# Subtracting each head's score maximum inside its key scores' PSUM bank instead of adding rows of maxima to the queries

## Chip, cores and metric

One Trainium2 chip, 8 cores, one batch element of (256, 128) on each. The metric is the device time in microseconds of the slowest core.

## What is computed

Two gated blocks after one another on each batch element, cut here to what matters:

```python
x = x + tanh(g_xattn[0]) * attention_0(layernorm(x), ctx)      # 16 heads of 8, image/text mask
x = x + tanh(g_ffn[0])   * fp6_linear(layernorm(x))             # blocks of 32, both sides quantised
x = x + tanh(g_xattn[1]) * attention_1(layernorm(x), ctx)      # 16 heads of 8, key bias, padding mask
x = x + tanh(g_ffn[1])   * experts(layernorm(x))                # 8 experts, top 2, then a layernorm
# attention: softmax(q k^T * scale + mask) v for each head, then the output projection
```

Softmax here subtracts each query's largest score before the exponential. The sum of exponentials comes out of the same matmul as the weighted values, by a column of ones in the values.

## The kernel before

**Data.** D = 128 and S = 256 fit a single tile each, so nothing is streamed: weights are loaded once, and every stage works on whole tiles. A matmul is exact enough because each operand is split into a rounded high part and a low part (`hi`, `lo`). The 16 heads stand in four columns t = 0..3 of `stacks_sb`, four heads i = 0..3 of a column at partitions 32i. Each head's 32 rows hold the high and low parts of its 8 dimensions, the mask rows, and one row (`ROW_MAX`, 24) for the maximum. A score matmul contracts 32 rows only, so the heads of a column use different row groups of TensorE.

**Both attentions** do the same for each head. `query_scores` (L336, matmuls L345 and, in layer 0, the causal part L350) puts queries on partitions and keys on columns into a bank of `QS`. VectorE's `maxima` (L790) reduces it to one maximum per query, written into column 32i+24 of `mxp`. When four heads of a column are done, `max_rows` on TensorE (L354, matmuls L358) multiplies `mxp` with a negated identity, which turns the four maxima into four rows of negated maxima; VectorE's `max_rows` (L802, add L805) adds them to the column of queries. Only then can `key_scores` (L361, matmuls L372 and L377) run: keys on partitions, queries on columns, into a bank of `KS`, and the maximum is already subtracted since the keys have a one in row 24. ScalarE takes the exponential (L634) into `P`, and `weigh` (L381, matmuls L392) multiplies `P` with the values of four heads, 8 matmuls, which the profile shows as 16 records. After two columns the result is copied (`pvs`), turned (L401) and divided by the sums (L832, L835 on VectorE).

**The order** on each engine is written out by hand in `attention`, once for TensorE, once for ScalarE and once for VectorE. The four banks of `QS` are a ring, shared by query scores and max rows (`IN_RING`, `FREED`), and each user waits for the semaphore count at which its bank was read. Three warming matmuls on zeros (L287) stand before the max rows of columns 1 and 2. In layer 0 `after` puts the stacking of columns 2 and 3 (L304, L309) between the query scores.

**Beside the attentions**, ScalarE makes the rounded high parts of the experts' weights in quarters of 1024 columns (`split_high`, `w1h` and `w2h`), three of them between the columns of layer 0 and two between those of layer 1; POOL makes the low parts (`low_part`, L1051), which need them. POOL also does the root of each layernorm (L1037) and `pq` of the fp6 steps (L1119). VectorE does the fp6 steps of the weight in pieces: six after the last maxima of layer 0 (up to L883), three (L887, L890, L894) after the first division, three after the second. The selection table `wsel` of the experts is loaded into `P` once layer 0 has left it.

## Time and profile before

| | |
|---|---|
| median of 3 runs | 119.94 us (119.86 to 120.82) |
| the profiled execution | 119.86 us, span 117.9 us on the slowest core (the others 113.4 to 116.1) |
| attention of layer 0, first query score to last weighing | 14.42 to 36.11 us |
| attention of layer 1, the same | 56.51 to 78.0 us |
| TensorE busy | 98.5 us, 84% of the span |
| VectorE, ScalarE, POOL busy | 72.7, 54.7, 46.3 us |
| mean granted TensorE clock | 0.797 of 2.4 GHz |

All times in rows are from the span's start. PE is TensorE's matmuls, PEld its weight loads, DVE VectorE, ACT ScalarE, POOL GpSimd, SP the queue that issues most DMAs. PEclk is the clock that TensorE was granted as a share of 2.4 GHz; it has two levels, 0.50 and 1.00, and a value between them is a mean over a stretch with both. A duration of a matmul includes its way through the array, so that matmuls overlap; a group of them is read from the first start to the last end. Idle time of an engine is put down to what ended it.

### The profile page before, as it was taken

The page shows a single profiled execution, that of the slowest core. Times are in us where ns is not written, and L with a number is a line of the kernel's source. Part 1 is how long each engine was busy: PE and PEld are TensorE (multiplying, and loading weights), DVE is VectorE, ACT ScalarE, POOL GpSimd, SP SyncE. Part 2 cuts the span into 40 slices and gives each one's busy share as a digit, 9 for nine tenths or more (in the row PEclk, how much of TensorE's full clock was granted, in tenths as well). Part 3 has the DMA queues.
Part 4 walks back from the last instruction along what each step waited for, and adds up shares of the span by engine and source line. Part 5 has one row for each costly group of instructions (what it writes and reads, how often), then busy time and mean ns, then how long its engine had stood idle before and what let it go on. Part 6 is the DMA issues. An engine that isn't in the chain of part 4 may idle for free.

```text
span 117.9 us, 2186 instructions; the slowest of 8 cores (113.4 to 117.9 us)
## 1 busy us (share of the span) xinstructions
PE 98.5 (84%) x768; PEld 80.8 (68%) x768; DVE 72.7 (62%) x225; ACT 54.7 (46%) x126; POOL 46.3 (39%) x68
## 2 busy tenths in 40 slices
PE   6949899999598883985599975988799999999750
PEld 6938789787475782862488453547599999999630
DVE  6633287555483796511685675214399949999862
ACT  0523353553941297321409297711279876667000
POOL 7538038999210142289950707000400013233330
PEclk9995875555557999555555599589999999999999
DMA  2893799971001000000000000000000000000001
GB/s 74 167 287 76 276 314 420 342 253 50 11 0 22 0 6 0 6 0 0 0 0 0 0 0 6 0 0 0 0 8 0 0 0 0 0 0 6 0 0 44
DMA packets 3388, 6.99 MB, mean 59 GB/s; under 512 B 785, under 2 KB 2066, under 8 KB 3250
## 3 DMA queue, kind: packets, MB, share of 16 engines
q1 hardware_dynamic: 3202, 6.67, 18.2%
q10 hardware_dynamic: 176, 0.18, 0.5%
q8 instruction: 6, 0.10, 0.3%
q14 instruction: 4, 0.03, 0.1%
HBM read 6.72 MB, written 0.13 MB: 58 GB/s over the span
## 4 chain that ended last, share of the span: by engine, by line
PE 60%; issue 14%; ACT 8%; DVE 6%; DMA 5%; POOL 3%; SPq 1%; POOLq 1%; DVEq 0%; ACTq 0%
PE QS L345 9%; PE W L392 6%; DMA wqo<-in_qo 5%; PE KS L372 3%; PE QS L464 3%; PE QS L470 3%; PE QS L467 3%; PE KS L487 3%; PE KS L287 3%; PE KS L298 3%; ACT w2h L611 2%; PE QS L358 2%; PE W L287 2%; PE KS L489 2%; PE KS L488 2%
## 5 line engine op out<-in xcount | busy, mean ns | idle before, releaser
L634 ACT ACTIVATE P<-KS 128x320 f32<-128x320 f32 (+1 forms) x30 | 13.7, 519 | 16.2 <-PE KS L372 8.2
L345 PE MATMUL QS<-stacks_sb 32*128 32x256 f32 (+1 forms) x64 | 14.9, 441 | 1.8 <-DVE mxp L799 1.0
L345 PEld LDWEIGHTS QS<-stacks_sb 32*128 32x128 f32 x64 | 10.8, 275 | 5.1 <-ACT stacks_sb L625 1.2
L956 DVE TENSOR_TENSOR stacks_sb<-P,stacks_sb 128x512 fp32r<-128x512 f32 x16 | 13.2, 822 | 0.5
L670 ACT ACTIVATE P<-QS,late 128x256 f32<-128x256 f32 x32 | 12.7, 493 | 0.0
L1051 POOL TENSOR_TENSOR w2l<-w2raw,w2h 128x1024 fp32r<-128x1024 f32 x4 | 9.4, 2350 | 7.9 <-ACT w2h L611 7.9
L372 PE MATMUL KS<-stacks_sb 32*128 32x256 f32 (+2 forms) x60 | 9.7, 416 | 3.1 <-DVE mxp L799 1.4
L287 PE MATMUL QS<-zeros 128*128 128x256 f32 x53 | 10.4, 360 | 1.2 <-DVE zeros L969 1.2
L392 PE MATMUL W<-P,vst 128*32 128x256 f32 (+2 forms) x128 | 11.2, 510 | 0.1
L799 DVE TENSOR_REDUCE mxp<-QS 128x2 fp32r<-128x512 f32 x16 | 10.1, 685 | 1.9 <-PE QS L345 1.9
L487 PE MATMUL KS<-stacks_sb,w2h 128*128 128x256 f32 x32 | 9.7, 304 | 0.7 <-DVE stacks_sb L956 0.7
L287 PEld LDWEIGHTS QS<-zeros 128*128 128x128 f32 x53 | 9.4, 264 | 1.2 <-DVE zeros L969 1.2
L372 PEld LDWEIGHTS KS<-stacks_sb 32*128 32x128 f32 x60 | 6.9, 274 | 4.2 <-DVE mxp L799 1.7
L1051 POOL TENSOR_TENSOR w1l<-w1raw,w1h 128x1024 fp32r<-128x1024 f32 x4 | 9.3, 2355 | 0.0
L464 PE MATMUL QS<-x3h,w1h 128*128 128x256 f32 x32 | 9.1, 283 | 0.0
L470 PE MATMUL QS<-x3l,w1h 128*128 128x256 f32 x32 | 9.0, 282 | 0.0
L467 PE MATMUL QS<-x3h,w1l 128*128 128x256 f32 x32 | 9.0, 280 | 0.0
L488 PE MATMUL KS<-stacks_sb,w2l 128*128 128x256 f32 x32 | 8.9, 279 | 0.0
L489 PE MATMUL KS<-stacks_sb,w2h 128*128 128x256 f32 x32 | 8.9, 279 | 0.0
L1150 POOL TENSOR_TENSOR w1raw<-w1raw 128x256 f32<-128x256 f32 x6 | 4.9, 811 | 9.9 <-DVE w1raw L965 9.8
L805 DVE TENSOR_TENSOR stacks_sb<-QS,stacks_sb 128x256 fp32r<-128x256 f32 x8 | 3.4, 425 | 8.5 <-PE QS L358 8.5
L287 PE MATMUL KS<-zeros 128*128 128x256 f32 x42 | 8.0, 341 | 0.0
(231 smaller groups left out, 235.9 us busy)
## 6 DMA issues: line engine op xcount, KB each, us to landing
w1raw<-in_w SPq DMA_DIRECT2D x4, 512.0 KB, 10.0
w2raw<-in_w SPq DMA_DIRECT2D x1, 2048.0 KB, 16.4
late<-in_late SPq DMA_DIRECT2D x1, 408.0 KB, 11.3
wkv<-in_kv SPq DMA_DIRECT2D x1, 320.0 KB, 10.9
wqo<-in_qo SPq DMA_DIRECT2D x1, 320.0 KB, 12.5
wqo<-in_qo SPq DMA_DIRECT2D x1, 256.0 KB, 6.4
wkv<-in_kv SPq DMA_DIRECT2D x1, 256.0 KB, 6.4
cin<-in_ctx ACTq DMA_DIRECT2D x1, 128.0 KB, 3.2
```

Of the source, the lines that this page charges most:

```text
L287: pe.matmul(dst, zeros[:, 0:128], zeros[:], start=start, stop=True, skip_group_check=True)
L345: last = pe.matmul(dst[:, at:at + nk], qs[l][r, t, qt * 128:qt * 128 + 128], ks[l][r, t, 0:nk], start=qt == 0, stop=True, skip_group_check ...
L372: last = pe.matmul(dst[:, b:e], ks[l][r, t, kt * 128:kt * 128 + 128], qs[l][r, t, a:z], start=kt == 0, stop=True, skip_group_check=True)
L392: last = pe.matmul(WV[t // 2][32 * i:32 * i + 32, a:z], vst[l][:, kt, NT * i + t], P[:, t % 2, i, b:e], start=(kt == 0 and t % 2 == 0), st ...
L464: pe.matmul(dst, w1h[:, w], x3h[:], start=True, stop=False)
L467: pe.matmul(dst, w1l[:, w], x3h[:], start=False, stop=False)
L470: pe.matmul(dst, w1h[:, w], x3l[:], start=False, stop=True).then_inc(s["h_ps"], 1)
L487: pe.matmul(dst, w2h[:, w], hh[:, e % 2, f], start=f == 0, stop=False)
L634: act.activation(P[:, t % 2, i, 0:cols], key_bank(n)[:, 0:cols], ACT.Exp, scale=SCALE).then_inc(s["exp_sb"], 1)
L670: act.activation(hr[:, e % 2, f], QS[:, 2 * (e % 2) + f // 2, (f % 2) * S:(f % 2) * S + S], ACT.Relu, bias=c("b1")[:, k:k + 1]).then_inc(s ...
L956: dve.tensor_tensor(hl[:, e % 2, f], hr[:, e % 2, f], hh[:, e % 2, f].bitcast(F32), ALU.subtract).then_inc(s["hl_sb"], 1)
L1051: pool.tensor_tensor(dst[:, h * n:h * n + n], src[:, h * n:h * n + n], hi[:, h * n:h * n + n].bitcast(F32), ALU.subtract).then_inc(s[signa ...
```

## The change

A head's maximum is no longer a row of the queries. `maximum` on VectorE writes it into a column of `row_max`. `key_scores` leaves its bank open, and `less_max` adds two more matmuls to it, one for each half of the queries: the weights are the maxima column, read 128 times, and the moving operand is a negated identity (`minus_eyes`), so that each key's row gets the negated maxima. These use all 128 rows; in layer 0 they are 128 and 192 columns wide, in layer 1 256. Query scores have three banks of `QS`, key scores the fourth and the three of `KS`. The order goes by pairs of heads, and `weigh` is issued in halves (kt). The warming matmuls inside the attentions are gone. The last head's exponential is in two parts.

The splits of the experts' weights leave the attentions of ScalarE: one stands behind each, the others in the stage between. POOL makes the high part of the first quarter of w1 itself and its low part right after `pq` of the weight; three low parts of w1 and all four of w2 follow the lny root. `wsel` is loaded with the other weights, into columns 384 to 511 of `P`, which layer 0 leaves alone.

```diff
-WARM = {'load': 22, 'x': 3, 'split': 6, 'rows': ({1: 3, 2: 3}, {1: 3, 2: 3}), 'weighed': 2, 'on': (3, 3), 'fp6': 20, 'lny': 12, 'lnz': 17, 'x3': 3, 'last': 2}
+WARM = {'load': 22, 'x': 3, 'split': 6, 'weighed': 2, 'on': (3, 3), 'fp6': 20, 'lny': 12, 'lnz': 17, 'x3': 3, 'last': 2}
...
-        neg_eye = sb("neg_eye", [128, 128], F32R)
+        minus_eyes = sb("minus_eyes", [128, 3 * 128], F32R)
...
-        mxp = sb("mxp", [128, 2, NT, 128], F32R)
+        row_max = sb("row_max", [128, 2, 2, H], F32R)
...
-        wsel_raw = P[0:2 * E, 0, 0:2].rearrange("p i n -> p (i n)")
+        wsel_raw = P[0:2 * E, :, :, 384:512].rearrange("p t i n -> p (t i) n")
...
+        def query_bank(n):
+
+            return QS[:, n % 3]
...
-            return KS[:, n % 3] if n < NKEYS - 1 else ring((NT - 1, 3))
+            return (QS[:, 3], KS[:, 2], KS[:, 0], KS[:, 1])[n % 4]
+
+        def counts(l, n):
+
+            return H * l + n + 1
...
+                    ("router_w_in", wrT[:], w_router), ("wsel_in", wsel_raw, wsel_in.rearrange("p (e n) -> p e n", e=E)), ("w2_in", w2raw[:], w2)):
                 sp.dma_start(dst, src).then_inc(s[name], 16)
-            sp.wait_ge(s["weighed_ps"], NT)
-            sp.dma_start(wsel_raw, wsel_in).then_inc(s["wsel_in"], 16)
...
-            def query_scores(l, t, i):
...
+            def query_scores(l, n):
+
+                t, i = n // NT, n % NT
...
-                free_bank(l, (t, i))
-                r, dst, at = slice(32 * i, 32 * i + 32), ring((t, i)), 0
+                if n >= 3:
+                    pe.wait_ge(s["max_sb"], counts(l, n - 3))
+                r, dst, at = slice(32 * i, 32 * i + 32), query_bank(n), 0
...
-            def max_rows(l, t):
-
-                pe.wait_ge(s["ring_free"], 20 * l + frees((t, 3)))
-                for qt in range(2):
-                    last = pe.matmul(half(ring(("rows", t)), qt), mxp[:, qt, t], neg_eye[:], start=True, stop=True)
-                last.then_inc(s["maxrow_ps"], 1)
-
-            def key_scores(l, t, i):
-
...
-                if 3 <= n < NKEYS - 1:
-                    pe.wait_ge(s["exp_sb"], 16 * l + n - 2)
...
+            def key_scores(l, n):
+
+                t, i = n // NT, n % NT
+                if n >= 4:
+                    pe.wait_ge(s["exp_sb"], (H + 1) * l + n - 3)
...
+            def less_max(l, n):
+
+                pe.wait_ge(s["max_sb"], counts(l, n))
+                dst = key_bank(n)
+                for qt in range(2):
+                    w = row_max[:, l, qt, n:n + 1].to_broadcast([128, 128])
+                    if l == 1:
+                        to = dst.rearrange("p (k q) -> p k q", k=2)[:, :, qt * 128:qt * 128 + 128]
+                        of = minus_eyes[:].rearrange("p (k q) -> p k q", k=2)[:, :, 0:128]
+                    elif qt == 0:
+                        to, of = dst[:, 0:128], minus_eyes[:, 0:128]
+                    else:
+                        to, of = dst[:, 128:320], minus_eyes[:, 128:320]
+                    last = pe.matmul(to, w, of, start=False, stop=True, skip_group_check=True)
                 last.then_inc(s["kscores_ps"], 1)
...
+            def weigh(l, t, kt):
+
+                if kt == 0:
+                    pe.wait_ge(s["exp_sb"], (H + 1) * l + NT * t + 4)
...
+                elif t == NT - 1:
+                    pe.wait_ge(s["exp_sb"], (H + 1) * (l + 1))
+                (a, z), (b, e) = q_range(l, kt), columns_of(l, kt)
+                for i in range(4):
+                    last = pe.matmul(WV[t // 2][32 * i:32 * i + 32, a:z], vst[l][:, kt, NT * i + t], P[:, t % 2, i, b:e],
+                                     start=(kt == 0 and t % 2 == 0), stop=(kt == 1 and t % 2 == 1), skip_group_check=True)
+                if kt == 1:
                     last.then_inc(s["weighed_ps"], 1)
...
-                for t in range(NT):
-                    if t in (1, 2):
-                        keep_warm(WARM["rows"][l][t], WV[t // 2], start=t == 1)
-                    max_rows(l, t)
-                    if t == 0:
-                        after(1)
-                    elif t + 1 < NT:
-                        weigh(l, t - 1)
-                    if t + 1 < NT:
-                        query_scores(l, t + 1, 3)
-                    for i in range(3):
-                        key_scores(l, t, i)
-                    if t + 2 < NT:
-                        query_scores(l, t + 2, 0)
-                        query_scores(l, t + 2, 1)
-                    key_scores(l, t, 3)
-                    if t + 2 < NT:
-                        query_scores(l, t + 2, 2)
+            def attention(l, between):
+
+                for n in range(3):
+                    query_scores(l, n)
+                key_scores(l, 0)
+                between()
+                less_max(l, 0)
+                for p in range(H // 2):
+                    for n in (2 * p + 3, 2 * p + 4):
+                        if n < H:
+                            query_scores(l, n)
+                    for n in (2 * p + 1, 2 * p + 2):
+                        if n < H:
+                            key_scores(l, n)
+                    less_max(l, 2 * p + 1)
+                    if p >= 2:
+                        weigh(l, p // 2 - 1, p % 2)
+                    if p < H // 2 - 1:
+                        less_max(l, 2 * p + 2)
                 turn_weighted(l, 0)
-                weigh(l, NT - 2)
-                for pair in ((0, 1), (2, 3)):
-                    weigh(l, NT - 1, pair)
+                for kt in range(2):
+                    weigh(l, NT - 1, kt)
                 keep_warm(WARM["weighed"], KS[:, 2, 0:S])
...
                     dst, w = QS[:, 2 * (e % 2) + f // 2, (f % 2) * S:(f % 2) * S + S], slice((FB * e + f) * 128, (FB * e + f + 1) * 128)
                     if e * FB + f == 0:
                         pe.wait_ge(s["x3h_sb"], 1)
-                        pe.wait_ge(s["w1h_sb"], 4)
+                        pe.wait_ge(s["first_w1h_sb"], 1)
+                        pe.wait_ge(s["w1h_sb"], 3)
...
-                ones = {("k", 0): eye_r[:, ROW_MAX:ROW_MAX + 1], ("k", 1): eye_r[:, ROW_MAX:ROW_MAX + 1], ("q", 0): None, ("q", 1): two_ones[:]}[kind, l]
                 act.wait_ge(s[f"{kind}{l}_ps"], t + 1)
                 dst = (ks if kind == "k" else qs)[l][:, t]
-                ins = (act.activation(dst, STACK[kind, l][t], ACT.Copy) if ones is None else
-                       act.activation(dst, STACK[kind, l][t], ACT.Identity, bias=ones))
+                ins = (act.activation(dst, STACK[kind, l][t], ACT.Identity, bias=two_ones[:]) if (kind, l) == ("q", 1) else
+                       act.activation(dst, STACK[kind, l][t], ACT.Copy))
                 ins.then_inc(s[f"{kind}{l}_act_sb"], 1)
...
+                last = columns_of(l, 1)[1]
+                for a, z in (columns_of(l, 0), columns_of(l, 1)) if n == H - 1 else ((0, last),):
+                    act.activation(P[:, t % 2, i, a:z], key_bank(n)[:, a:z], ACT.Exp, scale=SCALE).then_inc(s["exp_sb"], 1)
...
             def attention(l):
                 for t in range(NT):
+                    if t == 3:
+                        copy(pvs[:, 0], WV[0], "weighed_ps", 4 * l + 2, "pvs_sb")
                     for i in range(4):
                         exp_head(l, t, i)
-                        if (t, i) == (2, 2):
-                            copy(pvs[:, 0], WV[0], "weighed_ps", 4 * l + 2, "pvs_sb")
-                    if l == 0 and t < 3:
-                        split_high(w1h, w1raw, t, "w1_in", "w1h_sb")
-                    elif l == 1 and t < 2:
-                        split_high(w2h, w2raw, 2 + t, "w2_in", "w2h_sb")
                 copy(pvs[:, 1], WV[1], "weighed_ps", 4 * l + 4, "pvs_sb")
+                if l == 0:
+                    split_high(w1h, w1raw, 1, "w1_in", "w1h_sb")
+                else:
+                    split_high(w2h, w2raw, 3, "w2_in", "w2h_sb")
                 copy(onT[:], QS[:, 2, 0:S], "onT_ps", l + 1, "onT_sb")
...
             copy(wdT[:], QS[:, 2, 0:128], "wdT_ps", 1, "wdT_sb")
-            split_high(w1h, w1raw, 3, "w1_in", "w1h_sb")
-            copy(wsel[:], wsel_raw, "wsel_in", 16, "wsel_sb")
-            for k in (0, 1):
-                split_high(w2h, w2raw, k, "w2_in", "w2h_sb")
+            for k in (2, 3):
+                split_high(w1h, w1raw, k, "w1_in", "w1h_sb")
+            split_high(w2h, w2raw, 0, "w2_in", "w2h_sb")
             copy(xdT[:], KS[:, 0, 0:S], "xdT_ps", 1, "xdT_sb")
+            split_high(w2h, w2raw, 1, "w2_in", "w2h_sb")
+            copy(wsel[:].rearrange("p (e n) -> p e n", e=E), wsel_raw, "wsel_in", 16, "wsel_sb")
             for t in range(NT):
                 stack_column("k", 1, t)
+            split_high(w2h, w2raw, 2, "w2_in", "w2h_sb")
             copy(xnT[1][:], W[:, 0:S], "lnyT_ps", 1, "lnyT_sb")
             high_part("q", 1)
...
-            def maxima(l, t, i):
-
...
+            def maximum(l, n):
+
+                dve.wait_ge(s["qscores_ps"], counts(l, n))
+                src = query_bank(n)
...
                 if l == 0:
-                    n = n_keys(0, 0)
-                    dve.tensor_reduce(mxp[:, 0, t, to:to + 1], src[:, 0:n], AX, ALU.max)
-                    last = dve.tensor_reduce(mxp[:, 1, t, to:to + 1], src[:, n:n + S], AX, ALU.max)
+                    k = n_keys(0, 0)
+                    dve.tensor_reduce(row_max[:, 0, 0, n:n + 1], src[:, 0:k], AX, ALU.max)
+                    last = dve.tensor_reduce(row_max[:, 0, 1, n:n + 1], src[:, k:k + S], AX, ALU.max)
                 else:
-                    last = dve.tensor_reduce(mxp[:, :, t, to], src.rearrange("p (q k) -> p q k", q=2), AX, ALU.max)
-                last.then_inc(s["ring_free"], 1)
-
-            def max_rows(l, t):
-
-                dve.wait_ge(s["maxrow_ps"], 4 * l + t + 1)
-                dve.tensor_tensor(qs[l][:, t], ring(("rows", t))[:, 0:S], qs[l][:, t].bitcast(F32), ALU.add).then_inc(s["ring_free"], 1)
+                    last = dve.tensor_reduce(row_max[:, 1, :, n], src.rearrange("p (q k) -> p q k", q=2), AX, ALU.max)
+                last.then_inc(s["max_sb"], 1)
...
-                dve.wait_ge(s["mxp_set"], 1)
-                if l == 1:
-                    dve.wait_ge(s["maxrow_ps"], NT)
-                for i in range(4):
-                    maxima(l, 0, i)
-                for t in range(NT):
-                    if t + 1 < NT:
-                        maxima(l, t + 1, 0)
-                    max_rows(l, t)
-                    if t + 1 < NT:
-                        for i in (1, 2, 3):
-                            maxima(l, t + 1, i)
+                for n in range(H):
+                    maximum(l, n)
...
-            pool.tensor_scalar(neg_eye[:], ident, -1.0, None, ALU.mult).then_inc(s["rounded"], 1)
+            for a, w in ((0, 128), (128, 64), (192, 128)):
+                pool.tensor_scalar(minus_eyes[:, a:a + w], ident[:, 0:w], -1.0, None, ALU.mult).then_inc(s["rounded"], 1)
...
             scaled(gbo[1], c("bo")[:, 128:256], 2)
             scaled(ggam, c("gamma"), 3)
             scaled(gbet, c("beta"), 3)
-            for h in (0, 1):
-                low_part(w1l, w1raw, w1h, h, "w1h_sb", "w1l_sb")
-
...
             scaled_powers(0, "wdq_sb")
+            n = E * FB * 128 // 4
+            pool.wait_ge(s["w1_in0"], 16)
+            pool.tensor_copy(w1h[:, 0:n], w1raw[:, 0:n]).then_inc(s["first_w1h_sb"], 1)
+            low_part(w1l, w1raw, w1h, 0, "first_w1h_sb", 1, "w1l_sb")
...
             with_bias(r2, x2, gbo[1], 5, "r2_sb")
-            for h in (2, 3):
-                low_part(w1l, w1raw, w1h, h, "w1h_sb", "w1l_sb")
+            for h in (1, 2, 3):
+                low_part(w1l, w1raw, w1h, h, "w1h_sb", h, "w1l_sb")
             for h in range(4):
                 if h == 3:
                     pool.wait_ge(s["q1_ps"], NT)
-                low_part(w2l, w2raw, w2h, h, "w2h_sb", "w2l_sb")
+                low_part(w2l, w2raw, w2h, h, "w2h_sb", h + 1, "w2l_sb")
```

TensorE's order in layer 1, of before: from the max rows of the first column to the query scores behind those of the second. L345 are query scores, L358 max rows, L372 key scores, L287 warming matmuls, L392 the weighing; `KS`, `QS` and `W` are PSUM.

```order
L358 MATMUL QS<-neg_eye,mxp 128x128 x2
L345 MATMUL QS<-stacks_sb 128x256 x2
L372 MATMUL KS<-stacks_sb 128x256 x6
L345 MATMUL QS<-stacks_sb 128x256 x4
L372 MATMUL KS<-stacks_sb 128x256 x2
L345 MATMUL QS<-stacks_sb 128x256 x2
L287 MATMUL W<-zeros 128x256 x3
L358 MATMUL QS<-neg_eye,mxp 128x128 x2
L392 MATMUL W<-P,vst 32x256 x8
```

TensorE's order in layer 1, of the changed kernel: one pair of heads with the first half of a weighing, and the next up to its second half. L330 are query scores, L354 key scores, L375 the subtraction of `less_max`, L392 the weighing.

```order
L330 MATMUL QS<-stacks_sb 128x256 x4
L354 MATMUL KS<-stacks_sb 128x256 x4
L375 MATMUL KS<-minus_eyes,row_max 128x2x128 x2
L392 MATMUL W<-P,vst 32x256 x4
L375 MATMUL KS<-minus_eyes,row_max 128x2x128 x2
L330 MATMUL QS<-stacks_sb 128x256 x4
L354 MATMUL KS<-stacks_sb 128x256 x2
L354 MATMUL QS<-stacks_sb 128x256 x2
L375 MATMUL KS<-minus_eyes,row_max 128x2x128 x2
L392 MATMUL W<-P,vst 32x256 x4
```

A column of four heads had one crossing to VectorE and back for all four; a pair now has a subtraction of its own for each head, and the weighing stands in halves between the two.

POOL's order in the changed kernel, from the last bias of layer 0 to the last low part. L1092 is `pq`, L1098 the high part of the first quarter, L1026 low parts, L1012 roots, L1021 biases.

```order
L1016 TENSOR_SCALAR gbet<-late,gate 128x128
L1092 TENSOR_TENSOR pq<-eb,scl 128x128 [waits wdq_sb_eb]
L1098 CAST w1h<-w1raw 128x1024 [waits w1_in0]
L1026 TENSOR_TENSOR w1l<-w1raw,w1h 128x1024 [waits first_w1h_sb]
L1012 TENSOR_TENSOR rstd_lnf<-veps_lnf,halfs 128x2 [waits lnf_veps]
...
L1012 TENSOR_TENSOR rstd_lny<-veps_lny,halfs 128x2 [waits lny_veps]
L1021 TENSOR_TENSOR r<-x,gbo 128x256 [waits scaled,lny_sb]
L1026 TENSOR_TENSOR w1l<-w1raw,w1h 128x1024 [waits w1h_sb] x3
L1026 TENSOR_TENSOR w2l<-w2raw,w2h 128x1024 [waits w2h_sb] x3
L1026 TENSOR_TENSOR w2l<-w2raw,w2h 128x1024 [waits w2h_sb,q1_ps]
```

Before, two low parts of w1 stood ahead of `pq`, and nothing between it and the lnf root; two instead of three low parts of w1 followed lny.

## Rows read from the trace of the kernel before

**Rows 1.** Windows by granted clock; columns: us, PE, PEld, DVE, ACT, POOL busy, PEclk, DMA share, GB/s
```profile
16.30:36.30 20.00, 18.78 (x192) 14.73 (x192) 12.22 (x46) 10.17 (x25) 13.36 (x19) 0.50 0.52 181
46.80:67.20 20.40, 17.22 (x105) 12.84 (x107) 10.57 (x24) 6.71 (x14) 12.56 (x7) 0.50 0.00 1
67.40:74.20 6.80, 4.77 (x54) 3.14 (x48) 4.03 (x7) 5.67 (x11) 2.61 (x2) 0.99 0.01 2
```

**Rows 2.** Waits of the page: who waited for whom, us, times, longest
```profile
DVE stacks_sb L805 <- PE QS L358: 8.5, 8, 1.6
```

**Rows 3.** Chain that ended last, in order of time: start us, us, what
```profile
22.18 0.32 PE QS L358 x2
22.50 1.23 PE W L392 x16
...
36.11 0.67 PE KS L287 x2
...
57.44 0.70 DVE mxp L799
...
60.17 0.62 PE QS L358 x2
...
63.67 0.94 PE W L287 x3
...
64.93 1.87 PE W L392 x16
```

**Rows 4.** Timeline of TensorE: start us, us, engine, line, operation, shapes, count
```profile
15.88 0.27 PE L309 MATMUL KS<-w2l,spread_to 32*128 32x256 f32 x1
...
48.93 2.93 PE L287 MATMUL KS<-zeros 128*128 128x256 f32 x12
...
61.30 0.87 PE L372 MATMUL KS<-stacks_sb 32*128 32x256 f32 x6
...
62.00 1.08 PE L345 MATMUL QS<-stacks_sb 32*128 32x256 f32 x3
...
69.67 1.07 PE L392 MATMUL W<-P,vst 128*32 128x256 f32 x16
```

**Rows 5.** Timeline of VectorE and ScalarE, layer 1
```profile
61.17 2.48 DVE L799 TENSOR_REDUCE mxp<-QS 128x2 fp32r<-128x512 f32 x4
...
62.13 2.14 ACT L634 ACTIVATE P<-KS 128x512 f32<-128x512 f32 x4 [4.86 <-PE KS L372]
```

**Rows 6.** Timeline of VectorE and POOL, end of layer 0
```profile
31.65 0.42 DVE L805 TENSOR_TENSOR stacks_sb<-QS,stacks_sb 128x256 fp32r<-128x256 f32 x1 [1.46 <-PE QS L358]
...
33.89 0.40 POOL L1119 TENSOR_TENSOR pq<-eb,scl 128x128 f32<-128x128 f32 x1 [3.81 <-DVE eb L883]
...
37.12 0.26 DVE L832 RECIPROCAL rsum<-QS 128x16 f32<-128x16 f32 x1 [1.83 <-PE QS L401]
```

**Rows 7.** Single lines (ns min/median/max, starts), a group with mean ns, POOL's timeline
```profile
L956 DVE TENSOR_TENSOR stacks_sb<-P,stacks_sb x16: 691/693/1119, 89.1 to 110.4; 128x512 fp32r<-128x512 f32 x16
...
L890 DVE TENSOR_TENSOR yq<-yq,ib x3: 279/293/482, 34.7 to 43.6; 128x128 f32<-128x128 f32 x3
...
L1051 POOL TENSOR_TENSOR w2l<-w2raw,w2h x4: 2342/2349/2362, 55.8 to 70.7; 128x1024 fp32r<-128x1024 f32 x4
...
L1069 POOL CAST rows<-rows_raw 128x768 fp32r<-128x768 f32 x1 | 0.8, 824 | 2.4 <-DMA rows_raw<-in_rows 2.4
...
42.96 0.94 POOL L1119 TENSOR_TENSOR pq<-eb,scl 128x128 f32<-128x128 f32 x2 [1.13 <-DVE eb L883]
```

**Rows 8.** Timeline, end of layer 1's attention
```profile
78.16 0.39 ACT L611 ACTIVATE pvs<-W 128x256 f32<-128x256 f32 x1 [2.21 <-PE W L392]
...
80.14 0.38 ACT L611 ACTIVATE onT<-QS 128x256 f32<-128x256 f32 x1 [1.60 <-PE QS L440]
...
82.43 0.17 DVE L744 TENSOR_SCALAR veps_lnz<-mv_lnz 128x2 f32<-128x2 f32 x1
```

97 lines of the change are left out of this document (29 added, 68 removed).

## The prediction

> **What bounds the kernel now.** I read the granted clock by stage first, then the chain of waits in order of time, then the timeline of both attentions, then single lines.
>
> The stages [rows 1]: TensorE is busy 18.78 of 20.00 us in the attention of layer 0, and the granted clock there is 0.50, that is 1.2 GHz. It is 0.50 again up to 67.2, and 0.99 (2.4 GHz) only for the last part of layer 1's attention, after a stretch with three warming matmuls, a pair of max rows and sixteen weighing records in a row (63.67 to 66.8). In the first stretch VectorE is busy 61% and POOL 67%, ScalarE 51%, and POOL's work is not what attention waits for. So attention is bound by TensorE at half clock, and by the hand-over in each group of four heads: VectorE sat idle 8.5 us over 8 groups until the negated maxima had been turned into rows (L358), before L805 could add them to the queries [rows 2]; key scores and exponentials come behind that.
>
> The chain [rows 3] shows the group's price at 1.2 GHz: three warming matmuls 0.94, two max-row matmuls behind them 0.32 (0.62 where TensorE had waited), sixteen weighing records 1.87 in layer 1 and 1.23 in layer 0. Layer 0's attention leaves TensorE at 36.11, layer 1's at 78.16, where the last copy of weighted values starts [rows 8].
>
> **What goes and what comes.** Per layer four pairs of max rows, six warming matmuls and four adds on VectorE go. In their place each of the 16 heads gets two full-height matmuls (L375 of the changed kernel), of 128+192 columns in layer 0 and 256+256 in layer 1: 64 matmuls more against 16+12 fewer. Nothing now forces a group of four to wait: head n waits for its own maximum only. The order is by pairs of heads: two query scores, two key scores (four heads, hence four different row groups), one subtraction, half a weighing, one subtraction.
>
> Prices at 1.2 GHz. *Scores:* six matmuls of three row groups started at 61.30 and the next group at 62.00 [rows 4], so they run side by side; with the first load in it that is 0.7, and for the eight of a pair in a running stream I take 0.5. *Subtraction:* the warming matmuls are full-height and 256 columns wide, and 12 take 2.93 [rows 4], 0.24 each: layer 1 pays 4 x 0.24 = 0.95 a pair. For layer 0 the max rows give 0.32 for 256 columns [rows 3], so 0.37 for 320 and 0.74 a pair. *Half a weighing:* 0.94 and 0.62. A loaded pair is then 0.50+0.95+0.94 = 2.4 us in layer 1 and 0.50+0.74+0.62 = 1.86 in layer 0; without weighing (pairs 0 and 1) 1.45 and 1.24.
>
> Can others follow? In layer 1 VectorE does four maxima in 2.48 and ScalarE four exponentials in 2.14 [rows 5], 1.25 and 1.1 us a pair; in layer 0 both have 384 and 320 columns instead of 512, so they are no slower. At these rates TensorE sets the pace at 1.2 GHz and VectorE nearly does at 2.4, where sixteen weighing records took 1.07 [rows 4] and a loaded pair's work is half: 1.2 to 1.35 us.
>
> In that full-height price the weight loads are hidden: 12 loads and 12 matmuls fit into 2.93 us [rows 4]. The Trainium skill (TensorE: Matmul & The Clock Gate, section The mechanism) says that a load overlaps a running matmul only where row groups differ; by that each of the 64 would pay its own load, on that page's 128 columns at 1.2 GHz an estimate of 0.107 us each, 6.8 us in all. The trace disagrees for a run of full-height matmuls, and the sum goes by the trace.
>
> *Layer 0, all at 1.2 GHz:* the last columns are stacked on TensorE at 16.15 [rows 4], the two bare pairs take 2.5, six loaded ones 11.2, the turn of the first half 0.6, the last weighing 1.23: 31.7 instead of 36.11, a gain of 4.4. Each loaded pair at full clock saves 0.7, the tail 0.9; with three such pairs the gain is 7.4. *Layer 1:* the first maximum ends at 58.14 [rows 3], the first subtraction by 58.8, bare pairs 2.9, loaded 14.4, turn 0.6, last weighing 1.87: 78.6, which is 0.4 **later** than 78.16. A loaded pair at full clock saves 1.05, the tail 1.1: two such pairs gain 2.8, four 4.9, all six 7.0.
>
> So the clock decides. It came back in layer 1 where full-height work (warming, rows, weighing) filled the engine from 63.67 to 66.80 [rows 3], and in the changed stream about three quarters of a loaded pair (1.89 of 2.4 us; 1.36 of 1.86 in layer 0) is full-height, with no idle time between. I take it to come back part way in both: 5.5 us for layer 0 (between 4.4 and 7.4) and 4.5 for layer 1 (between -0.4 and 7.0, near the case of four pairs).
>
> **What is moved beside it.** ScalarE: the w1h and w2h splits leave the middle of the attentions (they stood where it idled) and one, about 1.05, follows the last copy. In layer 1 that copy ends at 78.55, the split would end at 79.6, and onT's copy is not due until 80.14: hidden, 0.5 to spare. Then POOL's last low part (2.35) runs to about 82.0, and the lnz root, which follows it, is due at 82.60 [rows 8]: hidden, with 0.6 to spare; if the chain shortens or the split slips past that, the rest is paid one for one. After layer 0 three splits instead of four copies stand ahead of xdT's copy, worth nothing, since that copy starts when its input is there. Key columns copied without a bias save 0.1 on the way into layer 0. SP issues wsel earlier into unused columns: nothing waited for it.
>
> POOL in layer 0 is the one that can hurt. After `pq` it now casts a quarter of w1 (768 columns took 824 ns, so 1.1) and subtracts 1024 columns (2.35) [rows 7]: POOL is taken for 3.45 us just when VectorE does the second half of the weight's fp6 steps, between the two normalisations. Does that matter? L956 took 693 ns in the middle and once 1119; L890 279 to 293 and once 482, the last starting at 43.6, inside POOL's two `pq` from 42.96 to 43.90 [rows 7]: an elementwise VectorE operation waits there until POOL's is over. The Trainium skill (SBUF — State Buffer, section Who interferes with whom) names this: a VectorE instruction with two SBUF inputs is blocked for the whole of a GpSimd one that reads SBUF; the trace agrees in those rows, but shows it against operations of 0.4 to 0.8 us only.
> In time: `pq` started at 33.89, 1.8 after VectorE's last add ended (32.07), and the second reciprocal at 37.12 [rows 6]. With the last maximum over at m, `pq` runs to m+2.3, the cast to m+3.4, the low part to m+5.8. The first reciprocal comes near m+2.2, behind a subtraction (0.4), half a weighing (0.6), the turn (0.6) and three hand-overs of 0.2; `ib` (L887) and `yq` (L890), after it and its products, come at m+2.8, so they hang behind POOL. The second reciprocal, due near m+4.3 (the turn's end at m+2.0, weighing 1.23, copy 0.5, turn 0.6), starts near m+6.4. That is 2.1 us at most and nothing at least (if both fit ahead of it); I take 1.5.
>
> **The sum.** 5.5 + 4.5 + 0.1 - 1.5 = 8.6 us off the profiled execution's 119.86 us (span 117.9, 1.96 around it): 111.3. That execution is 0.08 under the median of 119.94, so the forecast stands for the median as well.
>
> **Rivals.**
> *A, the clock stays at 1.2 GHz in both attentions.* For it: it stayed there through all of layer 0, three warming matmuls per group notwithstanding [rows 1]. Against: less of that time was full-height. 4.4 - 0.4 + 0.1 - 2.1 = 2.0 off: 117.9 us.
> *B, the clock is back early in both and nothing on VectorE is held up.* 7.4 + 7.0 + 0.1 = 14.5 off: 105.4 us. VectorE's 1.25 us a pair and the one-pair run-in make it the floor.
> *C, slower: a full-height matmul needs all four row groups, so the scores before and after it no longer run side by side.* Place: the eight score matmuls of a pair. One after the other they take 8 x 0.24 = 1.9 instead of 0.5; two at a time 0.95, 0.45 more on 16 pairs, 7.2 us. At 1.2 GHz (case A) this gives 125.1, and it decides from 0.13 us a pair on (2.0 over 16). For it: every pair has two such barriers, before there was one in four heads. Against: the scores that began at 61.30 overlap although the full-height max rows of 60.17 were just ahead of them [rows 3, 4].
> *D, the change does not shorten what ends last:* layer 0 gains 4.4, layer 1 loses 0.4, and the hold-ups of POOL (2.1 in layer 0, up to 1 at lnz) and a lower clock behind attention eat the rest: 119 us.
>
> **How the numbers follow.** Forecast 0.62, A 0.14, B 0.14, C 0.05, D 0.05. The forecast is the first one's 111.3. The range leaves out C, D and the ends of A and B: 106.5 to 117.0. About 1% is what a measurement of this kernel tells from no change: faster by more takes the forecast, A (1.7%) and B, 0.90; within 1% is D, 0.05; slower is C, 0.05.
>
> **What would show it.** Right: no idle of VectorE behind max rows, the pairs in layer 1 each 2.2 to 2.6 us apart at clock 0.50 and 1.2 to 1.5 at 1.00, the clock back at 1.00 inside both attentions, layer 0's weighing over near 30.5 and layer 1's attention (first score to last weighing, 21.65 before) at about 17; `yq` or `ib` of the weight stretched to 1 us or more behind POOL's cast or low part, the second reciprocal late by 1 to 2 us; lnz's root starting right behind its input. Wrong: clock 0.50 up to the last weighing in both (A); scores of a pair taking 0.9 us or more (C); a VectorE pace of a pair over 1.5 us at full clock, or TensorE waiting for exponentials; fp6 steps of usual length (my 1.5 is then too much); POOL's last low part ending behind lnz's input.

## The result, and the profile after

The changed kernel takes 128.85 us, median of 12 executions (127.04 to 132.03), beside 120.55 (119.57 to 121.47) for the kernel before: ratio 1.063, 95% interval 1.056 to 1.070. It is slower; the forecast was 111.3 and its range ended at 117.0. In some executions of either kernel one core or die runs at a lower clock and ends later than the others, as core 3 does in the profiled one (129.9 us), so ratios leave such executions out and the rows below are of core 1 (span 124.3 us).

First where it went. I cut each core's timeline at the first query score and at the last copy of weighted values of each attention; medians of the eight cores, us:

| | layer 0's attention | between | layer 1's attention | behind it | span |
|---|---|---|---|---|---|
| before | 21.8 | 20.3 | 21.5 | 39.8 | 115.5 |
| after | 24.9 | 20.2 | 27.2 | 40.2 | 125.1 |

So 3.1 and 5.7 us were lost inside the attentions, and nearly nothing outside. The windows over the two, after; columns as in [rows 1]:

```profile
11.80:36.65 24.85, 24.84 (x239) 17.76 (x239) 11.90 (x44) 9.02 (x24) 11.80 (x19) 0.54 0.58 197
56.85:84.05 27.20, 26.84 (x163) 15.15 (x163) 10.93 (x19) 10.56 (x22) 8.66 (x4) 0.50 0.00 1
```

TensorE is busy nearly without a gap (24.84 of 24.85 us and 26.84 of 27.20). Its granted clock is 0.50 from 13.8 us to the end of layer 0's attention and through all of layer 1's; only between the two is it at 1.00, from 37.7 to 47.9. The stretch at 0.99 inside layer 1's attention of [rows 1] has no counterpart. Everybody else waits for TensorE; from the groups by line of VectorE, ScalarE and TensorE's loads (busy us, mean ns | idle before them):

```profile
L790 DVE TENSOR_REDUCE row_max<-QS 128x2 fp32r<-128x512 f32 x16 | 10.3, 687 | 10.2 <-PE QS L330 10.2
L624 ACT ACTIVATE P<-KS 128x320 f32<-128x320 f32 (+4 forms) x26 | 12.4, 490 | 21.9 <-PE KS L375 21.9
...
L375 PEld LDWEIGHTS KS<-minus_eyes,row_max 128*128 128x128 f32 x48 | 11.9, 313 | 6.7 <-issue 3.2
```

The wait for max rows of [rows 2] is gone, as planned; the waits that replace it are longer. TensorE's timeline gives the prices, one loaded pair of layer 1:

```profile
62.94 0.58 PE L330 MATMUL QS<-stacks_sb 32*128 32x256 f32 x2
62.95 0.58 PE L354 MATMUL KS<-stacks_sb 32*128 32x256 f32 x2
63.32 0.42 PE L330 MATMUL QS<-stacks_sb 32*128 32x256 f32 x2
63.33 0.42 PE L354 MATMUL KS<-stacks_sb 32*128 32x256 f32 x2
63.68 0.80 PE L375 MATMUL KS<-minus_eyes,row_max 128*128 128x256 f32 x2
64.40 1.08 PE L392 MATMUL W<-P,vst 128*32 128x256 f32 x8
65.42 0.80 PE L375 MATMUL KS<-minus_eyes,row_max 128*128 128x256 f32 x2
66.14 0.58 PE L330 MATMUL QS<-stacks_sb 32*128 32x256 f32 x2
```

Read starts against starts, since ends overlap. Scores 62.94 to 63.68, 0.74; a head's subtraction 63.68 to 64.40, 0.72; half a weighing 1.02; the second subtraction 0.72; in all 3.20 us a pair, where I had 2.4. In layer 0:

```profile
21.05 0.48 PE L330 MATMUL QS<-stacks_sb 32*128 32x128 f32 x2
...
21.57 0.27 PE L359 MATMUL KS<-eye,causal 32*128 32x64 bf16 x1
...
21.92 0.74 PE L375 MATMUL KS<-minus_eyes,row_max 128*128 128x128 f32 x2
22.59 0.66 PE L392 MATMUL W<-P,vst 128*32 128x128 f32 x8
23.18 0.74 PE L375 MATMUL QS<-minus_eyes,row_max 128*128 128x128 f32 x2
23.85 0.48 PE L330 MATMUL QS<-stacks_sb 32*128 32x128 f32 x2
```

Scores 0.87, of which 0.35 begin with the first of eight causal matmuls (21.57 to 21.92), subtractions 0.67 each, half a weighing 0.59 (the next one 0.80): 2.8 to 3.0 a pair, where I had 1.86. VectorE's fp6 steps between the two normalisations, which I had hanging behind POOL for 1.5 us:

```profile
36.03 0.93 DVE L863 TENSOR_SCALAR ib<-eb 128x128 int32<-128x128 int32 x1
36.99 0.29 DVE L866 TENSOR_TENSOR yq<-yq,ib 128x128 f32<-128x128 f32 x1
37.82 0.26 DVE L808 RECIPROCAL rsum<-QS 128x16 f32<-128x16 f32 x1 [0.27 <-PE QS L401]
```

`ib` is stretched, but the second reciprocal still waits for TensorE behind it.

### The profile page after: what moved, and what is told of

Read it like the earlier page. It is cut to its first block, busy times and chain, and to the rows that moved or that the text cites. A ratio compares the mean times of both kernels' runs of the same rounds, so it can differ in the third digit from the quotient of the medians.

```text
span 129.9 us, 2226 instructions; the slowest of 8 cores (123.0 to 129.9 us)
## 1 busy us (share of the span) xinstructions
PE 114.0 (88%) x804; PEld 87.6 (67%) x804; DVE 69.7 (54%) x216; ACT 55.6 (43%) x127; POOL 47.9 (37%) x71
## 4 chain that ended last, share of the span: by engine, by line
PE 71%; DVE 8%; DMA 6%; issue 5%; POOL 3%; ACT 2%; SPq 1%; POOLq 1%; DVEq 0%
PE KS L375 12%; PE W L392 10%; PE QS L330 8%; DMA wkv<-in_kv 6%; PE QS L375 4%; PE QS L458 3%; PE QS L464 3%; PE KS L481 3%; PE QS L461 3%; PE KS L277 3%; PE KS L483 2%; PE KS L482 2%; PE KS L299 2%; PE KS L288 2%; POOL w2l L1026 2%
## 5 line engine op out<-in xcount | busy, mean ns | idle before, releaser
L624 ACT ACTIVATE P<-KS 128x320 f32<-128x320 f32 (+4 forms) x26 | 12.4, 490 | 22.0 <-PE KS L375 22.0
L375 PE MATMUL KS<-minus_eyes,row_max 128*128 128x256 f32 (+2 forms) x48 | 17.8, 480 | 0.0
L1026 POOL TENSOR_TENSOR w2l<-w2raw,w2h 128x1024 fp32r<-128x1024 f32 x4 | 9.3, 2356 | 20.0 <-ACT w2h L601 20.0
L375 PEld LDWEIGHTS KS<-minus_eyes,row_max 128*128 128x128 f32 x48 | 11.9, 313 | 6.7 <-issue 3.2
L790 DVE TENSOR_REDUCE row_max<-QS 128x2 fp32r<-128x512 f32 x16 | 10.3, 687 | 10.2 <-PE QS L330 10.2
L392 PE MATMUL W<-P,vst 128*32 128x256 f32 (+2 forms) x128 | 14.3, 555 | 0.0
L330 PE MATMUL QS<-stacks_sb 32*128 32x256 f32 (+1 forms) x64 | 12.8, 494 | 0.5 <-DVE stacks_sb L778 0.5
L354 PE MATMUL KS<-stacks_sb 32*128 32x256 f32 (+2 forms) x48 | 11.9, 467 | 0.0
L787 DVE TENSOR_REDUCE row_max<-QS 128x1 fp32r<-128x128 f32 x16 | 4.6, 285 | 12.3 <-PE QS L335 12.3
L330 PEld LDWEIGHTS QS<-stacks_sb 32*128 32x128 f32 x64 | 8.1, 307 | 3.8 <-issue 2.8
L1026 POOL TENSOR_TENSOR w1l<-w1raw,w1h 128x1024 fp32r<-128x1024 f32 x4 | 9.3, 2349 | 0.1
L277 PE MATMUL KS<-zeros 128*128 128x256 f32 x42 | 8.9, 365 | 0.0
## 6 DMA issues: line engine op xcount, KB each, us to landing
wkv<-in_kv SPq DMA_DIRECT2D x1, 320.0 KB, 13.5
wqo<-in_qo SPq DMA_DIRECT2D x1, 320.0 KB, 14.2
```

The costliest lines, as they stand in the source:

```text
L277: pe.matmul(dst, zeros[:, 0:128], zeros[:], start=start, stop=True, skip_group_check=True)
L330: last = pe.matmul(dst[:, at:at + nk], qs[l][r, t, qt * 128:qt * 128 + 128], ks[l][r, t, 0:nk], start=qt == 0, stop=True, skip_group_check ...
L375: last = pe.matmul(to, w, of, start=False, stop=True, skip_group_check=True)
L392: last = pe.matmul(WV[t // 2][32 * i:32 * i + 32, a:z], vst[l][:, kt, NT * i + t], P[:, t % 2, i, b:e], start=(kt == 0 and t % 2 == 0), st ...
L624: act.activation(P[:, t % 2, i, a:z], key_bank(n)[:, a:z], ACT.Exp, scale=SCALE).then_inc(s["exp_sb"], 1)
L1026: pool.tensor_tensor(dst[:, h * n:h * n + n], src[:, h * n:h * n + n], hi[:, h * n:h * n + n].bitcast(F32), ALU.subtract).then_inc(s[signa ...
```

## The experiments

The theory formed on this result was that the subtraction costs far more than its columns, because each one stands between matmuls of other heights: a first load that hides behind nothing, and a drain, in which the array empties before the next kind of work starts (theory S). Its rivals were the columns alone (C; not the prediction's rival C), and the clock as a thing of its own (K). All stage lengths are cut as above, medians of the eight cores of one execution; "before" is what ran beside each.

### 1. No subtraction

```diff
-                for qt in range(2):
...
-                    last = pe.matmul(to, w, of, start=False, stop=True, skip_group_check=True)
-                last.then_inc(s["kscores_ps"], 1)
+                final[n].then_inc(s["kscores_ps"], 1)
```

> The changed kernel without the 64 matmuls of L375: each key-score bank goes to the exponential as it is, so the outputs leave the maxima out; TensorE still waits for every maximum. Theory S (each subtraction costs its columns and two switches between quarter-height and full-height work, 0.67 us a head in layer 0 and 0.72 in layer 1): 32 heads give about 22 us back, less what VectorE's pace of 1.25 us a pair then takes: 106 to 110 us, clock 0.50 in both attentions. Rival C (only the columns cost, 0.37 and 0.48 a head): at most 13.6 us back, 115 or more. Rival K (full-height work is what the clock falls for): the granted clock comes back to 1.00 inside the attentions.

110.36 us (before 120.85; ratio 0.922, 0.893 to 0.952), just above S's range. Layer 0's attention 15.5, layer 1's 17.6: 9.4 and 9.6 us less than in the changed kernel. That is 0.59 a head, more than C's 0.37 and 0.48. The stage between them grew by 1.5 us (21.7), with the clock at 1.00 for 6.8 us there instead of 10.2 (core 1). Rival K's reading falls for most cores: on six of eight the clock is 0.50 here as well to the last weighing of layer 1. On cores 0 and 3 it came back inside that attention, at 61.3 and 56.7, and their layer 1 took 14.7 and 14.2. A pair of layer 1 in the timeline:

```profile
56.28 0.58 PE L330 MATMUL QS<-stacks_sb 32*128 32x256 f32 x2
...
57.03 1.08 PE L384 MATMUL W<-P,vst 128*32 128x256 f32 x8
58.04 0.58 PE L330 MATMUL QS<-stacks_sb 32*128 32x256 f32 x2
```

The scores take 0.75 here as well, with no subtraction near them. So my 0.5 was too low by itself, and not through the subtraction.

### 2. and 3. Few columns, and few rows

```diff
+                    to, of = (to[..., 0:16], of[..., 0:16])
                     last = pe.matmul(to, w, of, start=False, stop=True, skip_group_check=True)
```
```diff
+                    r = slice(32 * (n % NT), 32 * (n % NT) + 32)
+                    last = pe.matmul(to, w[r], of[r], start=False, stop=True, skip_group_check=True)
```

> The changed kernel with L375's two matmuls cut to 16 columns each block (16, 16 in layer 0; 2 x 16 each in layer 1): the same loads, waits and switches, nearly nothing streamed; most maxima are left out. Theory S: the columns are 0.27 us a head of layer 0 (320 at 1.2 GHz) and 0.43 of layer 1 (512), the rest stays: 16 x 0.24 + 16 x 0.37 = 9.8 us back, about 119, and 9 us or more above the kernel without subtraction. Rival C: within 3 us of the kernel without subtraction.

> The changed kernel with L375 contracting only the 32 rows of its head's own row group, all columns as before; three quarters of each maximum are left out. Theory S (a full-height matmul is a barrier between work of quarter height): no barrier is left, so scores, subtractions and weighing of different row groups overlap and loads hide: 8 us back or more, 121 or less, with an L375 record costing under 0.45 us a head. Rival C (what costs is the columns, whatever their height): within 2 us of the changed kernel.

Narrow: 123.87 us (ratio 1.030, 0.999 to 1.061), attentions 22.9 and 24.7. It is 13.5 us above the kernel without subtraction, so S holds and C falls. The gain on the changed kernel was 5 us, half of what I expected. The timeline shows why:

```profile
67.69 0.61 PE L376 MATMUL KS<-minus_eyes,row_max 128*128 128x32 f32 x2
68.23 1.08 PE L393 MATMUL W<-P,vst 128*32 128x256 f32 x8
69.24 0.61 PE L376 MATMUL KS<-minus_eyes,row_max 128*128 128x32 f32 x2
69.78 0.58 PE L330 MATMUL QS<-stacks_sb 32*128 32x256 f32 x2
```

Two matmuls of 32 columns take 0.54 us, two of 256 took 0.72. Three quarters of the price are not columns.

One row group: 117.37 us (ratio 0.981, 0.959 to 1.004), attentions 20.2 and 20.5, the clock 0.50 through layer 1's and for most of layer 0's. The same columns and as many loads, but 4.6 and 6.7 us less. Subtractions now start side by side with scores:

```profile
65.52 0.58 PE L376 MATMUL KS<-minus_eyes,row_max 32*128 32x256 f32 x1
65.53 0.58 PE L330 MATMUL QS<-stacks_sb 32*128 32x256 f32 x1
65.54 0.58 PE L354 MATMUL KS<-stacks_sb 32*128 32x256 f32 x1
```

S holds.

### 4. and 7. Fewer switches

```diff
                     less_max(l, 2 * p + 1)
-                    if p >= 2:
-                        weigh(l, p // 2 - 1, p % 2)
                     if p < H // 2 - 1:
                         less_max(l, 2 * p + 2)
+                    if p >= 2:
+                        weigh(l, p // 2 - 1, p % 2)
```
and for the seventh
```diff
-                    if p >= 2:
-                        weigh(l, p // 2 - 1, p % 2)
...
+                    if p >= 2 and p % 2 == 0:
+                        for kt in range(2):
+                            weigh(l, p // 2 - 1, kt)
```

> The changed kernel with the two subtractions of a pair one behind the other, ahead of the half weighing, so each loaded pair has three switches between kinds of work instead of four. Theory S: a subtraction right behind another costs 0.43 to 0.5 us instead of 0.72: 12 loaded pairs give 2.7 to 3.5 us, about 125.5. Rival V: the second maximum of the pair is not there yet, TensorE waits for VectorE, and the time stays within 1 us or rises.

> The changed kernel with the two subtractions of a pair together, as in the paired one, and weighing whole, sixteen matmuls in every second pair, so two pairs have five switches instead of six. Theory S: 6 switches fewer over both layers, 0.25 to 0.3 each, 1.5 to 2 us under the paired one: about 118. Rival V (a pair without weighing is too short for VectorE or the exponentials, TensorE waits there): the same as the paired one or slower.

Paired: 119.67 us (ratio 1.005, 0.987 to 1.023), three times the gain expected. Layer 0, at 0.50 as before, is 23.6 instead of 24.9: 0.2 for each of six pairs, the switch. Layer 1 is 20.6 instead of 27.2:

```profile
65.90 0.58 PE L330 MATMUL QS<-stacks_sb 32*128 32x256 f32 x2
...
66.64 0.80 PE L375 MATMUL KS<-minus_eyes,row_max 128*128 128x256 f32 x2
67.23 0.63 PE L375 MATMUL QS<-minus_eyes,row_max 128*128 128x256 f32 x2
67.79 1.08 PE L392 MATMUL W<-P,vst 128*32 128x256 f32 x8
68.80 0.58 PE L330 MATMUL QS<-stacks_sb 32*128 32x256 f32 x2
...
72.75 0.64 PE L392 MATMUL W<-P,vst 128*32 128x256 f32 x8
73.32 0.38 PE L330 MATMUL QS<-stacks_sb 32*128 32x256 f32 x1
```

Two subtractions take 1.15 instead of 1.44, a pair 2.90 instead of 3.20: 1.8 us for six pairs. The other 4.8 are the clock, which is back at 1.00 from 71.5 on core 1 (half a weighing 0.57 instead of 1.01). The stage between is 18.9 instead of 20.2, with the clock at 1.00 for 13.0 us there instead of 10.2 (core 1). With whole weighings 118.14 us (ratio 0.988, 0.966 to 1.010), attentions 23.0 and 19.2, as S expected.

### 5. and 10. What was moved beside it

The fifth is the kernel before with the moves alone; the tenth takes the one on POOL back, in the paired kernel with whole weighings.

```diff
             scaled_powers(0, "wdq_sb")
...
-            pool.tensor_copy(w1h[:, 0:n], w1raw[:, 0:n]).then_inc(s["first_w1h_sb"], 1)
-            low_part(w1l, w1raw, w1h, 0, "first_w1h_sb", 1, "w1l_sb")
...
             with_bias(r2, x2, gbo[1], 5, "r2_sb")
...
+            pool.tensor_copy(w1h[:, 0:n], w1raw[:, 0:n]).then_inc(s["first_w1h_sb"], 1)
+            low_part(w1l, w1raw, w1h, 0, "first_w1h_sb", 1, "w1l_sb")
```

> The kernel before, its attention untouched, with only what was moved beside it: w1's first high part cast on POOL with its low part behind `pq` in layer 0, ScalarE's other splits behind the last copy of each attention and ahead of and behind xdT's. Theory M (the moves are hidden): within 0.5% of the kernel before, 120 to 121. Rival P (what I had priced, POOL's cast and low part against VectorE's `ib` and `yq`, up to 2.1 us, and a later lnz): 1 to 3 us slower.

> The paired kernel with whole weighings, with POOL's cast and low part of w1's first quarter put behind r2, away from VectorE's fp6 steps between the two normalisations. Theory P (POOL holds VectorE's `ib` or `yq`: 0.93 us instead of 0.22 in the changed kernel, 0.86 and 2.49 where the moves stood alone): 0.3 to 1 us less than without the edit, `ib` at 0.22 and `yq` at 0.29. Rival H (all of it hidden, as the second reciprocal followed TensorE's turn directly in the changed kernel): no change within 0.3.

The moves alone: 121.75 us (121.13 to 124.29, 4 executions) beside 119.9 (117.71 to 122.46, 13), too few for an interval, and inside P's range. P's mechanism is there:

```profile
32.41 1.04 POOL L1125 CAST w1h<-w1raw 128x1024 fp32r<-128x1024 f32 x1
33.52 2.38 POOL L1054 TENSOR_TENSOR w1l<-w1raw,w1h 128x1024 fp32r<-128x1024 f32 x1
```
```profile
32.66 0.86 DVE L890 TENSOR_SCALAR ib<-eb 128x128 int32<-128x128 int32 x1
33.55 2.49 DVE L893 TENSOR_TENSOR yq<-yq,ib 128x128 f32<-128x128 f32 x1
36.22 0.25 DVE L835 RECIPROCAL rsum<-QS 128x16 f32<-128x16 f32 x1
```

0.22 and 0.29 us of work last 0.86 and 2.49, each until POOL's operation is over (`ib` has one tensor input and is held like `yq` with two), and from the last copy of weighted values to onT's it takes 2.90 us (34.38 to 37.28) instead of the 1.98 of the kernel before: 0.9. In the changed kernel the same stretch took 2.23 (36.65 to 38.88), 0.25 more, since TensorE's last weighing is late there. Layer 1's attention is longer as well (23.4 instead of 21.5), by the clock: it came back at 65.1 on core 0, which took 21.5 as before, at 70.1 to 72.3 on five cores, and on two only behind its end (24.2 and 24.5). With the cast moved away `ib` and `yq` are at 0.22 and 0.29 again (33.74 and 33.99 on core 1), yet the kernel measured 119.55 us (ratio 1.006, 0.997 to 1.016) against 0.988 (0.966 to 1.010) without that edit, with equal stages (23.0, 18.9, 19.2, 40.0). No gain to be seen, which is H's side; the intervals are too wide to rule out P's 0.3 us.

### 6. and 8. The clock

```diff
-                    last = pe.matmul(to, w, of, start=False, stop=True, skip_group_check=True)
+                    pe.matmul(to, w, of, start=False, stop=True, skip_group_check=True)
+                for to in ((dst[:, 0:256], dst[:, 256:512]) if l == 1 else (dst[:, 0:128], dst[:, 128:320])):
+                    last = pe.matmul(to, zeros[:, 0:128], zeros[:, 0:to.shape[-1]], start=False, stop=True, skip_group_check=True)
```
and, in the kernel before,
```diff
-                    if t in (1, 2):
-                        keep_warm(WARM["rows"][l][t], WV[t // 2], start=t == 1)
```

> The changed kernel with two more full-height matmuls of zeros behind each head's subtraction, as many columns again, so that nothing computed changes. By the prices at 1.2 GHz alone (a full-height pair right behind a full-height pair took 0.43 us of 512 columns, 0.27 of 320) this adds 16 x 0.43 + 16 x 0.27 = 11 us: about 139. Theory K (the clock falls and comes back by how much the engine streams, and the switches leave it too little): the granted clock comes back to 1.00 inside an attention and the time is well under 139, 128 to 134. Rival N (it makes no difference to the clock): 137 or more and 0.50 up to the last weighing.

> The kernel before without the three warming matmuls ahead of the second and third pair of max rows in each attention (12 in all, 0.94 us for three at 1.2 GHz). If they bring the clock back in layer 1 as I had read it: clock 0.50 throughout layer 1's attention and 1 to 3 us slower in spite of the matmuls saved. If the clock comes back by itself where enough of the rest is dense: 0 to 3 us faster.

Doubled: 131.11 us (129.32 to 132.22, 4 executions) beside 119.9. 64 more matmuls as wide as the old ones cost 2.3 us. They cost 6.7 in layer 0 (31.6, clock 0.50; 0.42 a head where I had 0.27: in the changed kernel two subtractions in a row take 1.10 there, so that the second one costs 0.43), and in layer 1 they gave 4.2 back (23.0 instead of 27.2), because the clock rose. Windows of layer 1, core 1:

```profile
58.00:72.00 14.00, 11.42 (x62) 8.75 (x61) 5.44 (x9) 4.98 (x10) 14.00 (x7) 0.50 0.00 0
72.00:82.00 10.00, 10.00 (x104) 6.51 (x103) 5.16 (x8) 5.56 (x10) 0.61 (x1) 1.00 0.01 2
```

K holds for layer 1, and the time lies inside its range. On core 0 of this execution the clock stayed at 1.00 through all of layer 0's attention, which took 18.9 us there instead of about 31.6:

```profile
12.02:30.95 18.93, 18.93 (x271) 15.05 (x272) 11.39 (x44) 8.99 (x25) 9.96 (x19) 1.00 0.81 261
```

Without its warming matmuls the kernel before takes 118.47 us (117.54 to 120.67). It stays at 0.50 up to about 75 instead of 64 (core 1), loses 1.5 us in layer 1 and wins 1.3 in layer 0; its ratio is 0.999 (0.992 to 1.006). So they did bring the clock back, as I had read it, and paid for themselves no more than that.

### 9., 11. and 12. A cheaper load

```diff
-        minus_eyes = sb("minus_eyes", [128, 3 * 128], F32R)
+        minus_eyes = sb("minus_eyes", [128, 3 * 128], BF16)
+        wT_sb = sb("wT_sb", [128, S], F32R)
...
-        row_max = sb("row_max", [128, 2, 2, H], F32R)
+        row_max = sb("row_max", [128, 2, 2, H], BF16)
...
-        wT = minus_eyes[0:2 * E, 0:S]
+        wT = wT_sb[0:2 * E]
```

`wT` of the experts had borrowed `minus_eyes` and gets a tile of its own.

> The paired kernel with whole weighings, its maxima and minus_eyes in bfloat16: what is subtracted is the maximum rounded, the same for all keys of a query, so the normalised weights are the same. Theory L (part of a switch is the load of a full-height fp32 weight block, 0.19 us and more in its rows, where the bf16 blocks of the causal mask took 0.11 to 0.13): 0.1 to 0.2 us a head, 3 to 5 us under the paired kernel with whole weighings, 113 to 115. Rival D (a switch is the draining of the array, whatever is loaded): within 1 us of it, 117 to 119.

> Both of the last two edits together: the sum of their gains, near 113 us by theories L and P, 117.5 or more by the rivals D and H. If VectorE's maxima have become the bound of a pair (1.25 us at full clock), less than the sum.

> The changed kernel in its own order (subtraction, half weighing, subtraction), only maxima and minus_eyes in bfloat16. In the order with pairs the edit was worth 2.7 us and the order itself (pairs together, weighing whole) about 10. Theory O (order and loads cost separately, each switch keeps its drain): a subtraction near 0.6 us instead of 0.72, 3 to 4 us under the changed kernel while the clock stays at 0.50, 124 to 126. Theory K (what the order gave in layer 1 was mostly the clock, which comes back once the engine streams more of the time): the clock comes back to 1.00 in layer 1's attention here too, and the time is 117 to 121.

The edit alone, in the changed kernel's own order: 115.49 us (115.42 to 115.61, 4 executions) beside 119.79 (119.19 to 120.91, 7). Two changed types take 13.4 us off the changed kernel and put it under the kernel before; the executions are too few for an interval, but the two ranges are 3.6 us apart. Attentions 20.9 and 17.9. That is under both ranges I had given, nearer to K's: in layer 1 the loads explain 16 x 0.18 = 2.9 of the 9.3 us, and the clock, back at 1.00 from about 62 on core 1, the rest. Layer 0, at 0.50, shows the price by itself:

```profile
25.65 0.45 PE L376 MATMUL KS<-minus_eyes,row_max 128*128 128x128 bf16 x2
26.03 0.66 PE L393 MATMUL W<-P,vst 128*32 128x128 f32 x8
26.62 0.45 PE L376 MATMUL QS<-minus_eyes,row_max 128*128 128x128 bf16 x2
27.00 0.47 PE L331 MATMUL QS<-stacks_sb 32*128 32x128 f32 x1
```

A subtraction is 0.38 instead of 0.67, with the same columns and the same four switches; in layer 1 0.54 (60.20 to 60.74) instead of 0.72. The edit changes the type of the streamed operand too, but little of the gain can come from there: the fp32 warming matmuls of [rows 4] take 0.24 us each for 256 columns at this clock, and the bfloat16 pair here 0.27 each. TensorE's loads grouped by line, for the paired kernel with whole weighings in fp32 (core 1, mean clock 0.820) and then in bfloat16 (core 0, 0.817):

```profile
L375 PEld LDWEIGHTS KS<-minus_eyes,row_max 128*128 128x128 f32 x48 | 10.1, 281 | 2.2 <-issue 0.9
```
```profile
L376 PEld LDWEIGHTS KS<-minus_eyes,row_max 128*128 128x128 bf16 x48 | 4.0, 117 | 2.8 <-issue 0.7 <-DVE row_max L792 0.6
```

In the order of pairs with whole weighings the edit gives 115.41 us (ratio 0.976, 0.963 to 0.989): 2.7 us under the same order in fp32, which is L's side and a little less than it expected; the attentions gave 5.0 us (19.6 and 17.6 instead of 23.0 and 19.2), and the stage between took 2.3 back (21.4 instead of 19.1). Of the 0.30 us that a subtraction of layer 0 cost above my price, the cheaper load takes away 0.29; S had named load and drain without parting them. And once the loads are cheap the order is worth nothing more that the whole time shows (115.49 against 115.41). Both edits of experiment 11: 114.49 us (112.86 to 116.16, 8 executions) beside 120.52 (118.05 to 125.8, 17), between the 113 of L and P and the 117.5 of their rivals. It is the lowest time here with a whole maximum subtracted, and each of its executions is under the lowest of the kernel before. Between it and 115.41 nothing is shown.

## Why the prediction was wrong

It gave -8.6 us; the stages give +9.2 (the medians of the slowest core +8.3). The 17.8 between them are 12.8 for prices and 6.0 for the clock, less 1.0 for what lies outside the attentions: +0.4 was measured there, where I had 1.5 - 0.1 = 1.4.

**Prices at 1.2 GHz, 12.8 us: the step that failed.** All at 0.50, I had layer 0 4.4 shorter and layer 1 0.4 longer; they are 3.1 and 5.7 longer.

*The subtraction* was priced at 0.37 and 0.48 from 12 full-height matmuls in a row and from the max rows, and measured 0.67 and 0.72: 16 x 0.30 + 16 x 0.24 = 8.6. The source row was true and did not apply. The warming matmuls of [rows 4] stream 256 columns each and load zeros time after time in one unbroken run; here each pair of matmuls starts behind another kind of work. I also had the nearer row and explained it away: two max-row matmuls took 0.62 at 60.17 [rows 3], which I put down to waiting. Cheaper loads took 16 x 0.29 + 16 x 0.18 = 7.5 off the prices at 1.2 GHz (layer 0's attention became 4.0 shorter, for 4.6 by the prices). Here I had set the Trainium skill aside (TensorE: Matmul & The Clock Gate, section The mechanism: a load overlaps a running matmul only where row groups differ). By that page the estimate for the 64 loads was 6.8 us. For the subtractions the measured 7.5 sides with the page; for twelve equal matmuls in a row [rows 4] the trace still disagrees with it.

*The scores of a pair* were put at 0.5 and are 0.87 and 0.74: 8 x 0.37 + 8 x 0.24 = 4.9. In layer 0 the eight that I had priced start within 0.52, and the other 0.35 are the causal matmuls behind them, a term that the sum left out. In layer 1 the row said 0.7 for six matmuls [rows 4]; to go below that for eight "in a running stream" had no row behind it.

*Half a weighing* was 0.08 low, 1.0 over both layers. These sum to 14.5, 1.7 more than the 12.8. About 1.0 of that are the pairs without weighing, whose two subtractions stand in a row and take 1.10 and 1.15 instead of 1.34 and 1.44; I did not follow the rest.

**The clock, 6.0 us.** I took it to come back part way, worth 1.1 in layer 0 and 4.9 in layer 1; it came back in neither, which is rival A. Both my reason for it and the reason against it counted busy time or full-height work. TensorE was busy 24.84 of 24.85 us and nearly half of a pair of layer 1 was subtraction, and the clock stayed at 0.50. I had also read [rows 1] too well: the clock came back in layer 1 of the kernel before, but fell again 4 us before the end of the attention, on every core (here core 4; columns as there):

```profile
74.20:77.40 3.20, 3.20 (x31) 1.48 (x34) 0.61 (x3) 1.74 (x4) 0.00 (x0) 0.50 0.00 0
```

In layer 1 the two misses hang together: paired subtractions, doubled ones and cheaper loads all brought the clock back. With subtraction in one row group it stayed at 0.50 to the end of that attention on every core, and without subtraction on six of eight. What decides it is not shown. Rival A's own time, 117.9, was 11 us too low, as it was built on the same prices.

**The prediction's rival C** named the right sign, but neither the mechanism nor the main place: the scores, where it put the loss, hold 4.9 of the 14.5, and they still start 0.01 us apart and run four abreast.

**POOL against VectorE** was right as a mechanism (0.93 instead of 0.22, and 2.49 with the moves alone) and 1.2 us too dear: 0.25 instead of 1.5. **The hidden terms held**: ScalarE's split and POOL's last low part cost at most the 0.4 us that everything behind layer 1 grew, and that part is 39.9 (39.8 before) even where layer 1's attention is down to 17.9 (experiment 12).

## What to carry to other kernels

A price read from a run of equal matmuls holds for a run of equal matmuls. For work that is dropped in between other work, look for the row where the same kind starts behind another kind, and take starts against starts. Where a full-height fp32 operand is exact enough in bfloat16 (here any value will do that is the same for all keys of a query), change its type before its place. And a term for the clock must not rest on busy time: TensorE was busy 24.84 of 24.85 us here, and stayed at half clock.
